# Attention scores through W Wᵀ, attention over x, the distance bias as a table added in the maximum pass

### What does this kernel compute?

```python
f = x @ W + b                                   # x: 4 x 1024 x 128
e = jnp.einsum('bsd,btd->bst', f, f)
e = e + distance_bias(S)[None, :, :]            # clip(|s - t|, 0, 10) * 0.01
out = jnp.einsum('bst,btd->bsd', jax.nn.softmax(e, axis=-1), f)
x = _layernorm(x + out)
# then: 16 experts (top 2 by a sigmoid router) and one shared expert
x = _layernorm(x + _mlp(x, shared_wg, shared_wu, shared_wd) + expert_weighted)
```

### What does the change do?

The host gives Wᵀ with b as one more column, W itself, a broadcast row of b, xᵀ, and all of x in its natural layout. TensorE makes A = W Wᵀ (and W b) once, then q = A xᵀ + W b for the own queries; the scores are q against xᵀ, which differs from the reference's scores by a constant per row that the softmax drops. Attention runs over x, and W is applied to its result in the place where it was transposed; b is added to the residual x. The distance bias lies in a table in SBUF, zero but for a band, of which each tile reads a shifted window: one VectorE instruction adds it to the scores, negates, writes them out and takes the minimum, and the exponential reads what it wrote. All loads but Wᵀ stand in one queue with no wait between them. GpSimd gets the low parts of x, one half of that of xᵀ and the residual with b, ahead of the expert tables, and `root` stands before and behind the last up split.

```diff
-            sp.dma_start(wx[:, 0:X_PARTS[1]], wx_d[:, 0:X_PARTS[1]]).then_inc(x_in0, 16)
-            sp.dma_start(wx[:, X_PARTS[2]:], wx_d[:, X_PARTS[2]:]).then_inc(x_in2, 16)
-            sp.wait_ge(x_in1, 16)
-            sp.wait_ge(const_in, 16)
+            sp.dma_start(xT[:, 0:OWN], xt_d[:, 0:OWN]).then_inc(x_in0, 16)
+            sp.dma_start(xT[:, OWN:], xt_d[:, OWN:]).then_inc(x_in1, 16)
+            sp.dma_start(bias[:, T_BAND:T_BAND + N_BAND], band_d).then_inc(band_in, 16)
+            sp.dma_start(const[:], const_d).then_inc(const_in, 16)
             sp.dma_start(xn[:], xn_d).then_inc(xn_in, 16)
             sp.dma_start(up_raw[:], up_d).then_inc(up_in, 16)
             sp.dma_start(dn_raw[:], dn_d).then_inc(dn_in, 16)
...
+            pool.memset(bias[:, 0:T_BAND], 0.0).then_inc(zero_ok, 1)
+            pool.memset(bias[:, T_BAND + N_BAND:], 0.0).then_inc(zero_ok, 1)
             pool.memset(minus_half[:], -0.5).then_inc(half_ok, 1)
             pool.memset(sig[:, :, E:], -1.0).then_inc(fill_ok, 1)
             pool.memset(top[:, :, 2:], -1.0).then_inc(fill_ok, 1)
-            pool.wait_ge(const_in, 16)
-            pool.tensor_copy(gw[:, 0:E], gate_w).then_inc(const_ok, 1)
-            pool.wait_ge(const_ok, 1)
-            pool.tensor_tensor(gw[:, E:2 * E], gate_w, gw[:, 0:E].bitcast(F32), ALU.subtract).then_inc(const_ok, 1)
-            pool.tensor_tensor(ident_2[:], ident, ident, ALU.add).then_inc(const_ok, 1)
+
+            def xT_low(h):
+                c = slice(h * OWN, (h + 1) * OWN)
+                pool.wait_ge(xT_hi_ok, h + 1)
+                pool.tensor_tensor(xT_lo[:, c], xT[:, c], xT_hi[:, c].bitcast(F32), ALU.subtract).then_inc(xT_pool_ok, 1)
+
+            def constants_ready():
+                pool.wait_ge(const_in, 16)
+                pool.tensor_copy(gw[:, 0:E], gate_w).then_inc(const_ok, 1)
+                pool.wait_ge(const_ok, 1)
+                pool.tensor_tensor(gw[:, E:2 * E], gate_w, gw[:, 0:E].bitcast(F32), ALU.subtract).then_inc(const_ok, 1)
+                pool.tensor_tensor(ident_2[:], ident, ident, ALU.add).then_inc(const_ok, 1)
+
+            def x_low(h):
+
+                blocks = slice(h * TB, (h + 1) * TB)
+                pool.wait_ge(x_hi_ok, h + 1)
+                pool.tensor_tensor(x_lo[:, blocks, :], xn[:, blocks, :], x_hi[:, blocks, :].bitcast(F32),
+                                   ALU.subtract).then_inc(x_lo_ok, 1)
+
+            def add_b():
+                pool.wait_ge(const_in, 16)
+                pool.wait_ge(xn_in, 16)
+                pool.tensor_tensor(xb[:], xn[:, 0:QT, :], b_row.unsqueeze(1).broadcast_to([P, QT, P]),
+                                   ALU.add).then_inc(xb_ok, 1)
...
+            xT_low(1)
+            x_low(0)
+            x_low(1)
+            constants_ready()
+            add_b()
             pool.wait_ge(half_ok, 1)
             pool.wait_ge(up_in, 16)
             split_up(0)
@@ -271,13 +300,13 @@
             split_up(5)
             split_up(6)
             split_up(7)
+            root(0)
             split_up(8)
+            root(1)
             pool.wait_ge(dn_in, 16)
             split_dn(0)
             split_dn(1)
             split_dn(2)
-            root(0)
-            root(1)
...
-            def project(n):
-
-                pe.wait_ge((x_in0, x_in1, x_in2)[n], 16)
-                a, e = X_PARTS[n] - C_X, X_PARTS[n + 1] - C_X
-                last = pe.matmul(ps[:, FT_BANK * BANK + a:FT_BANK * BANK + e], W, xT[:, a:e], start=True, stop=True)
-                if n:
-                    last.then_inc(fT_ps, 1)
-
-            def scores(k, h):
+            def square_w():
+
+                pe.wait_ge(wt_in, 16)
+                pe.matmul(bank(A_BANK, 0, P + 1), wt[:, 0:P], wt[:, 0:P + 1], start=True, stop=True).then_inc(a_ps, 1)
+
+            def project():
+
+                pe.wait_ge(x_in0, 16)
+                pe.wait_ge(a_ok, 1)
+                pe.matmul(bank(Q_BANK), ac[:, 0:P], xT[:, 0:OWN], start=True, stop=True).then_inc(q_ps, 1)
+
+            def scores(k):
 
                 rows = slice(k * P, (k + 1) * P)
-                begin = k * P - MAX_DISTANCE
-                if k == 2:
-                    pe.wait_ge(f_ok, 1)
+                own, other = bank(E_BANK[k]), bank(E_BANK[k] + 1)
+                if k == 0:
+                    pe.wait_ge(xT_hi_ok, 1)
+                    pe.wait_ge(q_hi_ok, 1)
                 if k == 3:
-                    pe.wait_ge(p_ok, 1)
-                c = slice(h * BANK, (h + 1) * BANK)
-                dst = bank(E_BANK[k] + h)
-                a, e = max(begin, c.start), min(begin + BW, c.stop)
+                    pe.wait_ge(max_ok, 3)
+                pe.matmul(own, qT_hi[:, rows], xT_hi[:, 0:OWN], start=True, stop=False)
                 if k == 0:
-                    pe.wait_ge(fT_hi_ok, h + 1)
-                pe.matmul(dst, fT_hi[:, rows], fT_hi[:, c], start=True, stop=False)
-                if a < e:
-                    pe.wait_ge(band_ok, 2)
-                    near = dst[:, a - c.start:e - c.start]
-                    pe.matmul(near, ident_r[:], band_hi[:, a - begin:e - begin], start=False, stop=False)
-                    pe.matmul(near, ident_r[:], band_lo[:, a - begin:e - begin], start=False, stop=False)
+                    pe.wait_ge(xT_hi_ok, 2)
+                pe.matmul(other, qT_hi[:, rows], xT_hi[:, OWN:], start=True, stop=False)
                 if k == 0:
-                    pe.wait_ge(fT_lo_ok, h + 1)
-                pe.matmul(dst, fT_lo[:, rows], fT_hi[:, c], start=False, stop=False)
-                last = pe.matmul(dst, fT_hi[:, rows], fT_lo[:, c], start=False, stop=True)
-                if h == NB - 1:
-                    last.then_inc(e_ps, 1)
-
-            def transpose_f(i):
-
-                src = (fT_hi, fT_lo)[i // NB]
-                if i == 0:
-                    pe.wait_ge(ident_ok, 1)
-                if i < NB:
-                    pe.wait_ge(fT_hi_ok, i + 1)
-
-                if i in (1, 2):
-                    pe.wait_ge(fT_lo_ok, i)
-                if i == 3:
-                    pe.wait_ge(pT_lo_ok, 1)
-                for j in range(TB):
-                    t = TB * (i % NB) + j
-                    last = pe.matmul(bank(F_BANK[i], j * P, (j + 1) * P), src[:, t * P:(t + 1) * P], ident_r[:],
-                                     start=True, stop=True)
-                last.then_inc(f_ps, 1)
+                    pe.wait_ge(xT_lo_ok, 1)
+                pe.matmul(own, qT_hi[:, rows], xT_lo[:, 0:OWN], start=False, stop=False)
+                if k == 0:
+                    pe.wait_ge(q_lo_ok, 1)
+                pe.matmul(own, qT_lo[:, rows], xT_hi[:, 0:OWN], start=False, stop=True)
+                pe.matmul(other, qT_lo[:, rows], xT_hi[:, OWN:], start=False, stop=False)
+                if k == 0:
+                    pe.wait_ge(xT_pool_ok, 1)
+                pe.matmul(other, qT_hi[:, rows], xT_lo[:, OWN:], start=False, stop=True).then_inc(e_ps, 1)
...
-                pe.wait_ge(f_ok, NB + h + 1)
+                if half == 0 and h == 0:
+                    pe.wait_ge(max_ok, 2)
+                if half == 0:
+                    pe.wait_ge(x_hi_ok, h + 1)
+                    pe.wait_ge(x_lo_ok, h + 1)
+                if half == 1 and h == 0:
+                    pe.wait_ge(pT_lo_ok, NB * HT)
                 done = NB * (HT * (half + 1) - 1) + h + 1
                 pe.wait_ge(pT_hi_ok, done)
+                for t in range(h * TB, (h + 1) * TB):
+                    pe.matmul(dst, x_hi[:, t, :], pT_hi[:, half, t, :], start=t == 0, stop=False)
+                    pe.matmul(dst, x_lo[:, t, :], pT_hi[:, half, t, :], start=False, stop=False)
                 pe.wait_ge(pT_lo_ok, done)
                 for t in range(h * TB, (h + 1) * TB):
-                    pe.matmul(dst, f_hi[:, t, :], pT_hi[:, half, t, :], start=t == 0, stop=False)
-                    pe.matmul(dst, f_lo[:, t, :], pT_hi[:, half, t, :], start=False, stop=False)
-                    last = pe.matmul(dst, f_hi[:, t, :], pT_lo[:, half, t, :], start=False, stop=t == KT - 1)
+                    last = pe.matmul(dst, x_hi[:, t, :], pT_lo[:, half, t, :], start=False, stop=t == KT - 1)
                 if h == NB - 1:
                     last.then_inc(oT_ps, 1)
 
-            def transpose_o(half):
-                pe.wait_ge(oT_ok, half + 1)
+            def project_o(half):
+                if half:
+                    pe.wait_ge(oT_act_ok, 1)
+                else:
+                    pe.wait_ge(oT_ok, 1)
                 for j in range(HT):
                     c = half * HALF + j * P
-                    last = pe.transpose(bank(ON_BANK[half], j * P, (j + 1) * P), oT[:, c:c + P], ident)
+                    last = pe.matmul(bank(ON_BANK[half], j * P, (j + 1) * P), oT[:, c:c + P], W, start=True, stop=True)
...
-            project(0)
-            project(1)
-            project(2)
-            transpose_f(0)
```

(180 more changed lines are left out.)

86 lines of the change are left out of this document (30 added, 56 removed).

### Where does the old version spend its time?

One profiled execution on the slowest core, in us unless ns is written; L12 is line 12 of the kernel. 1 busy time (PEld: TensorE's weight loads), 2 busy tenths in 40 slices (PEclk: granted clock), 3 DMA queues, 4 the chain that ended last, 5 costly groups with the idle time before them and its releaser, 6 DMA issues.

```text
span 64.2 us, 953 instructions; the slowest of 8 cores (62.2 to 64.2 us)
## 1 busy us (share of the span) xinstructions
PE 53.5 (83%) x301; PEld 43.3 (67%) x301; DVE 37.7 (59%) x111; ACT 31.3 (49%) x60; POOL 24.0 (37%) x43
## 2 busy tenths in 40 slices
PE   5968979999999999820299999999999999999200
PEld 1243568888899989610189999999957548889000
DVE  0000740776896748500964327799989599983930
ACT  0701273199979949260202222954674954924130
POOL 2000500005999999999040000000054991800620
PEclk9999999999999999999855559999999999999995
DMA  0693059898000000000000000000000000000022
GB/s 0 176 194 96 0 156 300 206 319 310 16 0 0 10 0 0 0 0 0 0 0 0 0 0 0 5 0 0 15 0 0 0 0 0 0 0 0 0 82 82
DMA packets 1348, 3.16 MB, mean 49 GB/s; under 512 B 160, under 2 KB 800, under 8 KB 1216
## 3 DMA queue, kind: packets, MB, share of 16 engines
q1 hardware_dynamic: 1056, 2.82, 15.6%
q10 hardware_dynamic: 288, 0.29, 1.6%
HBM read 2.85 MB, written 0.26 MB: 48 GB/s over the span
## 4 chain that ended last, share of the span: by engine, by line
PE 42%; POOL 24%; DMA 21%; issue 3%; DVE 2%; ACT 1%; POOLq 1%; ACTq 1%; SPq 1%
DMA up_raw<-up 12%; POOL up_lo L247 10%; PE ps L416 9%; DMA const_sb<-const 8%; PE ps L419 8%; PE ps L417 7%; POOL up_hi L245 5%; POOL dn_lo L261 5%; PE ps L457 4%; PE ps L482 3%; PE ps L485 3%; PE ps L483 3%; POOL dn_hi L259 2%; PE ps L397 1%; POOLq L62 1%
## 5 line engine op out<-in xcount | busy, mean ns | idle before, releaser
L416 PE MATMUL ps<-x1T_hi,up_hi 128*128 128x256 f32 (+1 forms) x30 | 10.5, 349 | 0.6 <-ACT x1T_hi L628 0.6
L419 PE MATMUL ps<-x1T_lo,up_hi 128*128 128x256 f32 (+1 forms) x30 | 10.0, 332 | 0.0
L417 PE MATMUL ps<-x1T_hi,up_lo 128*128 128x256 f32 (+1 forms) x30 | 9.8, 326 | 0.0
L641 ACT ACTIVATE sg<-ps 128x256 f32<-128x256 f32 (+1 forms) x14 | 5.7, 413 | 7.7 <-PE ps L419 7.2
L416 PEld LDWEIGHTS ps<-x1T_hi,up_hi 128*128 128x128 f32 x30 | 6.6, 220 | 1.2 <-issue 1.1
L877 DVE TENSOR_TENSOR h<-sg,ps 128x256 f32<-128x256 f32 (+1 forms) x14 | 6.1, 453 | 1.2 <-ACT sg L641 1.2
L419 PEld LDWEIGHTS ps<-x1T_lo,up_hi 128*128 128x128 f32 x30 | 6.6, 219 | 0.3 <-DVE x1T_lo L793 0.2
L417 PEld LDWEIGHTS ps<-x1T_hi,up_lo 128*128 128x128 f32 x30 | 6.7, 222 | 0.1
L748 DVE TENSOR_REDUCE nmax<-ps 128x1 f32<-128x1024 f32 x4 | 4.9, 1225 | 3.1 <-PE ps L336 3.1
L247 POOL TENSOR_TENSOR up_lo<-up_raw,up_hi 128x256 fp32r<-128x256 f32 (+1 forms) x9 | 6.3, 705 | 0.7
L285 POOL TENSOR_TENSOR hs<-hf_sh,hs 64x512 fp32r<-64x512 f32 x1 | 1.3, 1275 | 14.2 <-ACT hs L681 14.2
(11 more groups left out here) (122 smaller groups left out, 122.2 us busy)
## 6 DMA issues: line engine op xcount, KB each, us to landing
up_raw<-up SPq DMA_DIRECT2D x1, 1088.0 KB, 8.0
dn_raw<-dn SPq DMA_DIRECT2D x1, 576.0 KB, 9.6
wx_sb<-wx SPq DMA_DIRECT2D x1, 256.0 KB, 5.2
xn_sb<-xn SPq DMA_DIRECT2D x1, 256.0 KB, 4.4
out<-res SPq DMA_DIRECT2D x2, 128.0 KB, 1.7
wx_sb<-wx SPq DMA_DIRECT2D x1, 192.5 KB, 3.3
const_sb<-const ACTq DMA_DIRECT2D x1, 154.0 KB, 5.4
wx_sb<-wx ACTq DMA_DIRECT2D x1, 128.0 KB, 3.4
```

The lines of the kernel that those rows point to most:

```text
L416: pe.matmul(dst, up_hi[:, u, :], x1T_hi[:, a:e], start=True, stop=False)
L417: pe.matmul(dst, up_lo[:, u, :], x1T_hi[:, a:e], start=False, stop=False)
L419: return pe.matmul(dst, up_hi[:, u, :], x1T_lo[:, a:e], start=False, stop=True)
L641: act.activation(sg[:, n % SG_SLOTS, 0:e - a], bank(g_bank, g_col, g_col + e - a), ACT.Silu).then_inc(sg_ok, 1)
```

### How fast was the old version?

| | |
|---|---|
| time, median of 3 | 66.5 us (66.34 to 66.58) |
| the profiled execution, its own time | 66.38 us |
| its span (slowest core, first to last instruction) | 64.2 us; the eight cores 62.2 to 64.2 us |
| busy in the span | PE 83%, DVE 59%, ACT 49%, POOL 37% |
| 24.4 to 31.0 us | PE busy 3.05 of 6.60 us, POOL 5.73, granted TensorE clock 1.00 |
| 31.0 to 36.0 us | PE busy 4.31 of 5.00 us, granted clock 0.56 |
| 36.0 to 48.0 us | PE busy 12.00 of 12.00 us, granted clock 0.90, DVE busy 8.88 |
| loads, issue to landing | `up` 1088 KB 8.0 us, `xn` 256 KB 4.4 us, `const` 154 KB 5.4 us |

### Faster or slower?

The edit saved 2.9% of the run time.

In one comparison the kernel took 66.54 us before (66.34 to 66.74, 4 runs) and 64.83 us after the change (64.58 to 65.87, 4 runs). The ratio is 0.9713, with a 95% interval of 0.9658 to 0.9768: faster, by 1.7 us from median to median, and above the range that was given. Ratios count fast executions only, in which neither die (cores 0 to 3, cores 4 to 7) is longer than the other at a lower clock; the profiled one (64.86 us) is a slow one, but in the fast ones (64.57 to 64.79 us) the slowest cores (62.4 to 62.7 us) have mean clocks of 0.931 to 0.949 as well.

What follows compares the result with a forecast made beforehand. The prediction took GpSimd, not the attention, as the bound. From 66.5 us it took 5.2 for an earlier first expert matmul and 1.0 for TensorE's clock, giving 60.3 us, range 58.3 to 62.8.

Steps and rivals of the forecast that it cites:

- the order on GpSimd: GpSimd's queue: down splits and one up split leave rstd's way; rstd could begin near 24.1 us, not 29.77, 5.7 us less.
- The step that failed: Front part: half projection, no transposes of f, earlier first maximum bring attention 3 us sooner, about 24 us; splits at 15.2.
- The clock term: TensorE in the expert matmuls: a shorter idle stretch gives back part of the low clock, counted as 1 us.
- the way to the expert matmuls: Ahead of the expert stage: both sides meet near 24 to 25 us; first expert matmul from 32.13 to about 27, 5.2 us.
- GpSimd's four added operations: GpSimd ahead of the splits: four more operations of 128x512 at 1.29 us each, partly behind the exponential.
- The up table: Loads: one queue without the pause before 7.0 us lands it about 2 us earlier, despite about 0.45 MB more.
- the slower case: Attention on VectorE: maximum pass takes twice 1.2 us, 5 us more, clock stays low; about 67.5 us; chance of slower 0.04.

### Why was the prediction partly right and mostly too low?

The prediction was 60.3 us, with a range of 58.3 to 62.8 us; the changed kernel took 64.83 us.

**The main cause of the gain is the order on GpSimd.** The two small power operations that make rstd no longer stand behind the three down splits. The prediction said so, and the runs show it from both sides: with that move alone, on the kernel before, the time was 64.08 us (ratio 0.9648, 0.9559 to 0.9737), as good as the whole change (64.83 us, ratio 0.9713, 0.9658 to 0.9768); with the whole change but that move it was 70.57 us (ratio 1.0583, 1.0362 to 1.0803).

**The step that failed** is the front part of the attention: "an earlier first maximum should bring the attention in some 3 us sooner, so at about 24 us", and with it GpSimd "free for the splits at about 15.2 us". The prediction gave TensorE's matmuls there no price of their own, and so left them at that of the trace before, 0.23 us for a score matmul of 512 columns. After the change they ran 0.43 us apart until 13.5 us on the slowest core, eleven of them, which is 11 x 0.20 = 2.2 us, and the fp32 projection of xᵀ to q ahead of them took 2.05 us. With the gaps ahead filled, in a run told below, it took 1.10 us on core 0, so that is 0.95 us more. Together that is about the 3 us that the attention was late. The first maximum of the scores began at 11.5 to 12.7 us over the cores, later than the 10.2 to 11.3 us before.

From there both engines that rstd needs were late together: VectorE with the variance (ready at 27.18 us for about 24), and GpSimd with the splits (started at 18.20 us for 15.2), because ScalarE does its first exponential ahead of the high part of x that GpSimd wants first. The first rstd came at 27.26 us, for 24 to 25 us in the forecast.

What TensorE did ahead of the slow scores: six warm-up matmuls up to 3.5 us, then idle for 1.02 us until Wᵀ landed, for 0.48 us until A was copied, for 0.87 us until q's high part was there. The old front part had more work of its own to put there (both halves of the projection, the transposes of f). In the run that filled them, seven matmuls of constants that nobody reads in these gaps, together with eight around the first layer norm, gave first scores 0.22 to 0.31 us apart on all six cores that ran normally in the profiled execution, the variance at 23.7 to 25.0 us, the start of the splits at 15.6 to 16.8 us and rstd at 24.5 to 25.7 us, near the times that were forecast, and the kernel took 60.27 us.

The Trainium skill, "TensorE: Matmul & The Clock Gate", section "What's actually happening", says that "the default state is throttled, and activity releases the throttle". The trace agrees: 0.43 us between starts first and 0.23 us later, for one form of matmul, with TensorE at work all the while. The same page of the Trainium skill, section "Wait — 56ns, not 53.3ns?", gives 426.7 ns and 215.7 ns for 512 columns at the two rates; the first is what this trace shows, and the second is 0.23 us here.

**The clock term had the wrong sign for the slowest core.** The prediction counted 1 us back in the expert matmuls, because TensorE would idle for a shorter time ahead of the expert matmuls. It idles less (busy 5.18 of 6.60 us from 24.4 to 31.0 us on core 6, the slowest, for 3.05 on the slowest before), and four of eight cores kept a granted clock of 1.00 from 31 to 36 us and ended at 59.2 to 60.2 us. But the time is that of the slowest core, and core 6 fell to 0.50. Its stretch from the first expert matmul to the gates' transposes took 14.18 us, the slowest core before 13.39 us: 0.8 us lost and not 1 us won. So the span goes 64.2 - 2.3 (first expert matmul at 29.79 for 32.13 us) + 0.8 + 0.1 (behind that stretch) = 62.8 us. With seven matmuls of constants around the first layer norm alone all eight cores kept 1.00 and the time was 63.03 us. A gain that comes to some cores only does not shorten the time.

**That 60.27 us lies on the forecast of 60.3 us is luck.** With matmuls of constants in both places the slowest of those six cores had its first expert matmul at 28.51 us and its gates' transposes at 39.22 us. That is 3.6 us won on the way to the expert matmuls, where 5.2 us were forecast, and 2.7 us won in them (10.71 us for 13.39), where 1 us was: 64.2 - 3.6 - 2.7 + 0.1 = 58.0 us, its span. The clock term was the right idea and too small where the clock holds.

**What held.** GpSimd's four added operations took 1.29 to 1.61 us each, near the 1.29 us forecast. The up table was there before GpSimd wanted it. The new maximum pass took 1.22 us, so the slower case, a pass of twice that, did not come. The other half of that case did: a low clock in the expert matmuls. GpSimd's load was not the bound by itself: with the high part of the second half of x made ahead of the first exponential, the splits started at 15.07 us on core 0, GpSimd then waited 2.13 us for the variance, and the time was 64.63 us (ratio 0.9738, 0.9668 to 0.9808), the same.

**What stays open.** With the two operations moved alone, on the kernel before, three cores too ran their first scores 0.43 us apart. Why that front part holds the full rate in one execution and not in another is open. Nor were the matmuls of constants tried on the kernel before with the two operations moved, so what the rewritten attention is worth at full clock is not measured: the 60.27 us may owe nothing to it. Nor was the moved ScalarE instruction tried together with them, where GpSimd is the later side by 0.6 us on core 0. And one execution of that kernel took 266 us, for a reason that is not known.

### What carries over to other kernels?

Before a product is priced at the rate of the old trace, look at what TensorE does in the microseconds ahead of it in the new order: a rewrite that removes TensorE work and leaves it waiting on loads and copies can pay it back in a slower clock. Take the two parts of a change apart, the order of a small operation in another engine's queue and the rewritten arithmetic; here the first alone gave as much as both. On several cores, sum for the slowest one, and give no credit for a clock that only some of them keep.

### What did the runs show of the hardware?

The granted clock in the rows does not always show the half rate at the start. From 8.6 to 13.5 us core 6 of the changed kernel has a clock of 1.00, while its 512-column matmuls start 0.43 us apart. That is the rate of the expert stage at a granted clock of 0.50, where 256 columns take 0.21 us. The row of that stretch (columns as above):

```profile
8.60:13.50 4.90, 4.79 (x11) 3.80 (x12) 1.98 (x3) 1.07 (x2) 1.29 (x1) 1.00 0.94 294
```

On three cores of other traces the row of this stretch reads 0.50. One is core 6 of the kernel with matmuls of constants around the layer norm, whose scores ran 0.43 us apart until 13.7 us in the same way:

```profile
8.60:13.50 4.90, 4.90 (x13) 3.84 (x12) 1.67 (x3) 2.22 (x4) 1.29 (x1) 0.50 0.96 314
```

There the projection had taken 1.10 us and not 2.05 us, so the clock had been at its upper level and fell again before the scores; on the two others it had taken 1.20 and 1.56 us. On the core above, which read 1.00, TensorE had not yet run at the full rate. So the rows seem to show the low level only once the clock has changed; that is inferred from these four cores and not tested. The two cores of 264 us read 1.00 too, while their score matmuls started about 1.3 us apart. So the start of a kernel is to be read by the distance of starts. And the clock was worth more than the 1 us forecast: fifteen matmuls whose results nobody reads, on the busiest engine of the kernel, took it from 64.83 to 60.27 us (ratios to the kernel before of 0.9713 and 0.9064).
